# A rotation's turn moved from the projected weights onto the random matrix, in an eight-core hybrid attention block

## The chip, the cores and the metric

The program runs on the 8 cores of one Trainium2 chip. Each core computes half of the tokens of one of the four batch entries, with no traffic between cores. The metric is the device time of the slowest core, in microseconds (us), the median of several runs. TensorE is called PE below, VectorE DVE, ScalarE ACT, GpSimd POOL, SyncE SP.

## The reference

The block is four residual steps one after the other: a decaying linear attention, a feed-forward net with 4-bit weights, a second attention with random features and rotary positions, and the same net again. The change lies in the second attention alone:

```
def _rotate_half(x):
    x1, x2 = (x[..., :x.shape[-1] // 2], x[..., x.shape[-1] // 2:])
    return jnp.concatenate((-x2, x1), axis=-1)

def _softmax_kernel(x, R):
    n = jnp.sqrt(jnp.sum(x * x, axis=-1, keepdims=True))
    x = x / jnp.maximum(n, 1e-06)
    p = jnp.einsum('...d,ed->...e', x, R)
    feats = jnp.concatenate([jnp.sin(p), jnp.cos(p)], axis=-1)
    return feats / math.sqrt(F)
...
q = q * cos + _rotate_half(q) * sin
k = k * cos + _rotate_half(k) * sin
...
qp = _softmax_kernel(q, rand_matrix)
kp = _softmax_kernel(k, rand_matrix)
kv = jnp.einsum('bhsf,bhsd->bsfd', kp, v)
out = jnp.einsum('bhsf,bsfd->bhsd', qp, kv)
```

A head has 16 places. There are 16 query heads and 8 key and value heads, so the projection gives 256 + 128 columns for q and k and 128 for v. R has 8 rows, so a head of a token has 8 phases p.

## The kernel before, in words

The order of the work is written out by hand: one instruction stream for each engine, with semaphores between them. Most products are in three parts. Each operand is split into a high and a low half (names ending in `_hi` and `_lo`), and `three` (L1065 to L1070) issues high x high, high x low and low x high; a contraction over 256 takes six matmuls. Everything of the second attention is laid out for features on the 128 partitions and the core's own 256 tokens in the free dimension (`OWN`).

The stage around the change runs from the layer norm of the second attention to its phases:

- ACT writes the high half of the normalised, transposed input, `xT_hi` (L648, semaphore hi2), DVE the low half `xT_lo` (L734, lo2).
- PE projects. f counts the three tiles of 128 columns of q and k; their sums stand in the banks QK[0], QK[1] and QK[2], numbers 6, 7 and 0. The first 256 columns of a bank hold the projection, the second 256 the projection by the turned weights (columns 3 * P onward of `wb`, each head's two halves exchanged). For f = 0, `feat_by_high` (L1103, L1104) takes the eight matmuls that need only `xT_hi`, and `feat_by_low` (L1108) the four with `xT_lo`. For f = 1 and f = 2, `feat` issues 12 matmuls in a row (L1068 to L1070). The last matmul of an f raises `qk_b`.
- ACT squares the projection into `q_sq` (L652, waits for qk_b, raises q_sq). PE sums the squares over each head (`squares`, L1363: two matmuls for an f, each of which the profile shows as two records, as of any product in full fp32).
- DVE multiplies the projection with cos (L949, waits for q_sq) and the turned projection with sin, whose sign is in the table (L953), and raises `rope_parts` for each. For f = 0 and 1, POOL adds the two (L479, raises rope_pool).
- PE multiplies the result with the random matrix, `random_features` (L1375), out of `r_block`, in which R is repeated for the 8 heads of a tile, divided by two pi. For f = 0 and 1 it takes the sum that POOL made, two matmuls; for f = 2 it takes cos and sin parts as two terms of one sum, four matmuls. The last one raises `p_ready`. Between them stand `squares` and the value projection of the first token tile, `values_b(0)`, whose six matmuls write over bank 6 and so wait for rope_parts.
- DVE turns the sums of squares into reciprocal norms (L964 to L975, begun by squares_ready) with ACT's help for a root (L654). Then it multiplies the features by the norms (L981, waits for p_ready) and goes on to phases, differences, and with ACT and POOL to sines and products.

PE takes its matmuls in the order of its stream, and so does each other engine. Ahead of the stage, SP loads `wb` into `wb_f` (L369, after the first attention's weights in the same tensor were split), ACT copies it to `wb_hi` (L623) and POOL makes `wb_lo` (L453); `r_block` is made by DVE (L933) between two layer norms.

Of the kernel before, what the change touches and what calls it, by code (L numbers as in the profile page):

```python
# [24 lines left out]
P = 128  # L25
# [32 lines left out]
C2_COS, C2_SIN, C2_BLOCK_E = 0, OWN, 2 * OWN  # L58
C2_ALL = C2_BLOCK_E + HG * NE


V_BQK, V_BUP, V_BQ, V_BROT, V_SLOPE, V_SLOPE_COL, V_R = 0, 4, 12, 15, 18, 34, 36
V_ALL = V_R + NE

# [14 lines left out]
BIAS_COLS = HT // 2 * P  # L79
WB = 2 * (D + P) + P  # L80

# [17 lines left out]
def shape_constants(half):  # L99

    p = np.arange(P)
    pos, _ = orders(half)
    c = np.zeros((P, C_ALL), np.float32)
    c[:, C_IDENT:C_IDENT + P] = np.eye(P)
    dist = pos[None, :] - pos[:, None]
    c[:, C_DELTA:C_DELTA + P] = np.maximum(dist, 0)
    c[:, C_CAUSAL:C_CAUSAL + P] = dist >= 0
    c[:, C_POS:C_POS + P] = pos[None, :]
    c[:, C_BLOCK:C_BLOCK + P] = p[:, None] // HD == p[None, :] // HD
    c[:, C_HEAD:C_HEAD + HG] = p[:, None] // HD == np.arange(HG)[None, :]  # L110
# [22 lines left out]
    c2[:, C2_SIN:C2_SIN + OWN] = np.where((p % HD < NE)[:, None], -np.sin(ang), np.sin(ang))  # L133
    c2[:, C2_BLOCK_E:] = p[:, None] // HD == np.arange(HG * NE)[None, :] // NE
    return c, c2
# [16 lines left out]
def hybrid_block(nc, x, wqkv, wout, wb, wo, up_q, dn_q, lora, cols, rows, table, table2, out):  # L152
    with ExitStack() as ctx:
        def sb(name, shape, dt=F32):
            return ctx.enter_context(nc.sbuf_tensor(name, shape, dt))
# [12 lines left out]

        wb_f, wb_hi, wb_lo = sb("wb_f", [P, KT, WB]), sb("wb_hi", [P, KT, WB], F32R), sb("wb_lo", [P, KT, WB], F32R)
        qkv_f, qkv_hi, qkv_lo = (t[:, :, 0:3 * D] for t in (wb_f, wb_hi, wb_lo))  # L170
        wo_f, wo_hi, wo_lo = out_f, out_hi, out_lo
# [18 lines left out]
        q_decay, k_decay, blk_decay = sb("q_decay", [P, KT, P]), sb("k_decay", [P, H]), sb("blk_decay", [P, KT])  # L190
        r_block = sb("r_block", [P, HG, NE])

# [41 lines left out]
        for n in ("ident_in table_in x_in0 x_in1 x_in2 qkv_in0 qkv_in1 vec_in row_in lora_in up_in dn_in out_in wb_in wo_in table2_in moved_in0 moved_in1 "  # L234
# [3 lines left out]
                  "scores_ready probs_ready pv_done o_ready o_hi o_lo attn_out xb0 xb1 xb2 xb3 scores_moved probs_pool x1_ready x2_ready x2_oth "  # L238
                  "qk_b v_b_proj v_b rope_parts rope_pool q_sq squares_ready p_ready v_bias v_moved norm_chain norm_sq norm_root phase_chain phase_ready diff_dve diff_pool sin_ready sq_sin "
                  "mix_sums mix_ready prod_dve prod_pool prod_pair otr_ready spread_dve spread_act mixed_ready mixed_hi mixed_lo attn_b_out y_ready").split():  # L240
# [114 lines left out]
        def _(sp):  # L355
# [12 lines left out]
            sp.wait_ge(s["qkv_lo"], 6)  # L368
            sp.dma_start(wb_f[:], wb).then_inc(s["wb_in"], 16)  # L369
            sp.dma_start(cst2[:], table2).then_inc(s["table2_in"], 16)  # L370
# [13 lines left out]
        def _(pool):  # L384
# [318 lines left out]
        def _(dve):  # L703
# [211 lines left out]
            for t in range(2):  # L915
# [148 lines left out]
        def _(pe):  # L1064
# [301 lines left out]
            def values_b(t):  # L1366

                return tok(V_OUT[:, t * P:(t + 1) * P], xT_hi, xT_lo, tile(t), wb_hi, wb_lo, 6 * P, 7 * P)
# [10 lines left out]
            pe.wait_ge(s["r_block"], 1)  # L1379
# [68 lines left out]
def core_layout(inputs, core):  # L1448
# [10 lines left out]
    def columns(v):  # L1459
# [5 lines left out]
    wqk, bqk = np.concatenate([wq, wk], 1), np.concatenate([bq, bk])  # L1465
    turned = (np.arange(wqk.shape[1]) // HD * HD) + swap[np.arange(wqk.shape[1]) % HD]
    wo_rows = (within[:, None] * HD + np.arange(HD)[None, :]).reshape(-1)
    slopes = a["L0_attn_a_slopes"]
    cols = np.concatenate([
        columns(a["L0_attn_a_bqkv"][:2 * D]), columns(a["L0_ffn_b_up"]), columns(bqk), columns(bqk[turned]),  # L1470
        np.broadcast_to(slopes, (P, H)), columns(np.repeat(slopes, HD)), np.tile(a["L0_attn_b_rand_matrix"].T, (HG, 1))], 1)
    rows = np.concatenate([a["L0_attn_a_bqkv"][2 * D:], a["L0_attn_a_bout"], a["L0_ffn_b_down"], a["L0_attn_b_bo"], a["L0_attn_b_bv"]])
# [12 lines left out]
    for r in (R_DS, R_DS + DS_HALF):  # L1485
# [31 lines left out]
```

## Time and profile before

| | us |
|---|---|
| median of 3 runs | 121.34 |
| lowest and highest run | 121.16, 121.9 |
| the profiled execution, its own time | 121.8 |
| its span, slowest core (core 7) | 120.0 |
| spans of the eight cores | 117.7 to 120.0 |
| PE busy | 103.7 |
| DVE busy | 78.9 |
| ACT busy | 57.4 |
| POOL busy | 55.8 |

The span is from the first to the last instruction of a core; the run's own time has the start and the end of the program around it. A row of the timeline says when an instruction starts and how long it lasts; matmuls overlap in the pipeline, so the distance from one start to the next is what one costs, and the length of a row is longer than that. Where a row carries a number in brackets, the engine stood idle for so long ahead of it, with what ended the wait.

### The profile page before, as it was taken

How to read it: one execution, taken by the hardware profiler on the slowest of the kernel's cores; microseconds unless marked ns; L12 is line 12 of the kernel's file. 1: busy time of each engine (PE TensorE's matmuls, PEld its weight loads, DVE VectorE, ACT ScalarE, POOL GpSimd, SP SyncE). 2: the span in 40 equal slices, each digit the busy share in tenths (PEclk: the TensorE clock that was granted, in tenths of full speed). 3: DMA queues.
4: the chain of work that ended last, by engine and by line, in shares of the span. 5: the costliest groups of instructions: out<-in, count | busy, mean ns of one | idle time of the engine just before them, and what ended most of it. 6: DMA issues, size and time to landing. Idle time of an engine off the chain costs nothing.

```text
span 120.0 us, 2155 instructions; the slowest of 8 cores (117.7 to 120.0 us)
## 1 busy us (share of the span) xinstructions
PE 103.7 (86%) x834; PEld 87.4 (73%) x834; DVE 78.9 (66%) x178; ACT 57.4 (48%) x125; POOL 55.8 (47%) x50
## 2 busy tenths in 40 slices
PE   1900599999997999879999999999499999999990
PEld 1200298699542756469999999999399978899990
DVE  0037957496999977996638663579999766843311
ACT  4002588999991446577330323265930736223200
POOL 6000891195391999979796400522686900000000
PEclk9995557999999999999999999999958999999999
DMA  2999999960000030000000010000000000000011
GB/s 49 224 270 326 338 223 294 318 248 5 3 0 0 0 87 5 0 0 0 5 0 0 0 44 5 0 0 0 0 5 3 3 0 5 0 0 0 0 44 44
DMA packets 2762, 7.65 MB, mean 64 GB/s; under 512 B 448, under 2 KB 1088, under 8 KB 2496
## 3 DMA queue, kind: packets, MB, share of 16 engines
q1 hardware_dynamic: 2464, 6.73, 19.0%
q10 hardware_dynamic: 288, 0.79, 2.7%
q8 instruction: 6, 0.10, 0.3%
q14 instruction: 4, 0.03, 0.1%
HBM read 7.12 MB, written 0.26 MB: 62 GB/s over the span
## 4 chain that ended last, share of the span: by engine, by line
PE 73%; DVE 16%; DMA 7%; issue 2%; ACT 1%; SPq 0%; DVEq 0%
PE bank L1068 10%; PE bank L1070 10%; PE bank L1069 9%; DMA xin<-x 7%; PE bank L1413 6%; PE bank L1226 5%; PE bank L1083 3%; PE bank L1179 3%; PE bank L1077 3%; PE bank L1108 3%; DVE v_pad L303 2%; DVE rs_t L711 2%; PE bank L1124 2%; PE bank L1244 2%; PE bank L1103 2%; PE bank L1300 2%
## 5 line engine op out<-in xcount | busy, mean ns | idle before, releaser
L1068 PE MATMUL bank<-dn_hi,h_hi 128*128 128x256 f32 x40 | 11.5, 288 | 1.8 <-DVE h_lows L343 1.8
L1226 PE MATMUL bank<-q_heads,kT 128*128 128x512 f32 x24 | 12.1, 605 | 0.8 <-DVE attending L276 0.8
L1077 PE MATMUL bank<-cst,xn 128*128 128x128 f32 x22 | 5.0, 341 | 7.7 <-DVE xn L730 7.6
L1070 PE MATMUL bank<-dn_lo,h_hi 128*128 128x256 f32 x40 | 11.4, 284 | 0.0
L1069 PE MATMUL bank<-dn_hi,h_lows 128*128 128x256 f32 x40 | 11.3, 282 | 0.0
L631 ACT ACTIVATE h_hi<-bank 128x512 fp32r<-128x512 f32 x10 | 6.0, 599 | 10.9 <-PE bank L1070 9.0
L343 DVE SCALAR_TENSOR_TENSOR h_lows<-bank,h_hi 128x512 fp32r<-128x512 f32 x10 | 6.8, 687 | 6.7 <-ACT h_hi L631 6.7
L1077 PEld LDWEIGHTS bank<-cst,xn 128*128 128x128 f32 x22 | 2.8, 164 | 10.8 <-issue 6.9
L1068 PE MATMUL bank<-xT_hi,up_hi 128*128 128x256 f32 (+1 forms) x36 | 10.1, 281 | 0.0
L1069 PE MATMUL bank<-xT_hi,up_lo 128*128 128x256 f32 (+1 forms) x36 | 10.0, 279 | 0.0
L1070 PE MATMUL bank<-xT_lo,up_hi 128*128 128x256 f32 (+1 forms) x36 | 10.0, 278 | 0.0
L1068 PEld LDWEIGHTS bank<-dn_hi,h_hi 128*128 128x128 f32 x40 | 7.5, 189 | 2.0 <-DVE h_lows L343 2.0
L390 POOL TENSOR_TENSOR wb_lo<-wb_f,wb_hi 128x256 fp32r<-128x256 f32 x6 | 4.3, 742 | 9.9 <-ACT wb_hi L530 9.9
L408 POOL TENSOR_TENSOR decay<-decay,cst 128x1024 f32<-128x1024 f32 x2 | 4.8, 2392 | 8.5 <-ACT decay L554 8.5
L516 ACT ACTIVATE rs_t<-mv,eps 128x2 f32<-128x2 f32 (+1 forms) x6 | 1.8, 296 | 12.1 <-DVE mv L744 7.9
L1070 PEld LDWEIGHTS bank<-dn_lo,h_hi 128*128 128x128 f32 x40 | 7.6, 189 | 0.0
L1069 PEld LDWEIGHTS bank<-dn_hi,h_lows 128*128 128x128 f32 x40 | 7.5, 188 | 0.0
L739 DVE BATCH_NORM_STATS2 stats<-xin 128x6 f32<-128x256 f32 x4 | 1.6, 417 | 8.4 <-DMA xin<-x 8.4
L1069 PEld LDWEIGHTS bank<-xT_hi,up_lo 128*128 128x128 f32 x36 | 6.8, 190 | 0.1
L1068 PEld LDWEIGHTS bank<-xT_hi,up_hi 128*128 128x128 f32 x36 | 6.8, 189 | 0.1
L1070 PEld LDWEIGHTS bank<-xT_lo,up_hi 128*128 128x128 f32 x36 | 6.8, 190 | 0.0
L1226 PEld LDWEIGHTS bank<-q_heads,kT 128*128 128x128 f32 x24 | 3.9, 189 | 3.4 <-issue 2.7
(206 smaller groups left out, 329.0 us busy)
## 6 DMA issues: line engine op xcount, KB each, us to landing
up_f<-up_q SPq DMA_DIRECT2D x1, 1024.0 KB, 12.4
dn_f<-dn_q SPq DMA_DIRECT2D x1, 1024.0 KB, 16.9
wb_f<-wb SPq DMA_DIRECT2D x1, 896.0 KB, 9.9
wb_f<-wqkv ACTq DMA_DIRECT2D x2, 384.0 KB, 7.8
attending<-lora SPq DMA_DIRECT2D x1, 768.0 KB, 10.6
row<-rows SPq DMA_DIRECT2D x1, 576.0 KB, 14.1
xin<-x SPq DMA_DIRECT2D x2, 256.0 KB, 7.2
cst<-table SPq DMA_DIRECT2D x1, 372.5 KB, 9.3
```

What stands on the lines that cost most here:

```text
L343: dve.scalar_tensor_tensor(out=dst, in0=ps, scalar=0.0, in1=low(h_hi[:, ms, cols_]), op0=ALU.max, op1=ALU.subtract).then_inc(s[f"h_lo{k}"], 1)
L390: pool.tensor_tensor(qkv_lo[:, kt, c0:c1], qkv_f[:, kt, c0:c1], low(qkv_hi[:, kt, c0:c1]), ALU.subtract).then_inc(s["qkv_lo"], 1)
L408: pool.tensor_tensor(decay[:, sl, :], decay[:, sl, :], cst[:, C_CAUSAL:C_CAUSAL + P].unsqueeze(1).broadcast_to([P, HG, P]), ALU.mult).then ...
L631: act.activation(h_hi[:, ms, cols_], ps, ACT.Relu).then_inc(s[f"h_hi{k}"], 1)
L1068: pe.matmul(ps, a_hi, b_hi, start=start, stop=False)
L1069: pe.matmul(ps, a_lo, b_hi, start=False, stop=False)
L1070: return pe.matmul(ps, a_hi, b_lo, start=False, stop=stop)
L1077: ins = pe.transpose(features(ps)[:, kt, j * P:(j + 1) * P], xn[:, t, kt * P:(kt + 1) * P], ident)
L1083: pe.matmul(ps[:, 0:operand.shape[1]], operand[:, 0:P], operand, start=True, stop=True)
L1108: ins = pe.matmul(ps, w_hi[:, kt, c0:c0 + P], xT_lo[:, kt, cols_], start=False, stop=last and kt == KT - 1)
L1226: pe.matmul(S[i % 2][:, :], slot_keys(kT[:, g, :], sl), q_heads[:, g, h0:h0 + nh, QSLICE[sl]], start=True, stop=True).then_inc(s["scores_r ...
L1413: ins = pe.matmul(SUMS[t][g][:, 0:P], prod[t][:, c0:c0 + P], by_place, start=k == 0, stop=k == HKV - 2)
```

## The change

The turn (exchange of a head's halves, with a sign) is linear and acts on the same index over which the random matrix sums. So instead of projecting with turned weights, the kernel multiplies the plain projection with sin (no sign in the table) and sums it with a second, turned random matrix `r_turned`, whose rows are exchanged and whose signs are set by a second block mask in `table2`. The projection by turned weights goes away with its columns of `wb`, POOL's two adds go away, and the features of f = 0 and 1 are now sums of two terms as those of f = 2 were. The first eight projection matmuls of the stage are now those of f = 0 and f = 1 in two banks.

```
-WB = 2 * (D + P) + P
+WB = D + 2 * P
...
-            for f in range(2):
-                pool.wait_ge(s["rope_parts"], 2 * f + 2)
-                pool.tensor_tensor(rope[:, f, :], q_cos[:, f, :], q_sin[:, f, :], ALU.add).then_inc(s["rope_pool"], 1)
...
+            dve.scalar_tensor_tensor(out=r_turned[:], in0=vec[:, V_R_TURNED:V_R_TURNED + NE].unsqueeze(1).broadcast_to([P, HG, NE]), scalar=float(1.0 / (2.0 * np.pi)),
+                                     in1=cst2[:, C2_TURNED_E:C2_ALL].rearrange("p (h e) -> p h e", e=NE), op0=ALU.mult, op1=ALU.mult).then_inc(s["r_block"], 1)
...
-                dve.scalar_tensor_tensor(out=q_sin[:, f, :], in0=QK[f][:, OWN:2 * OWN], scalar=vec[:, V_BROT + f:V_BROT + f + 1],
+                dve.scalar_tensor_tensor(out=q_sin[:, f, :], in0=QK[f][:, 0:OWN], scalar=vec[:, V_BQ + f:V_BQ + f + 1],
...
-            feat_by_high([QK[0][:, 0:OWN], QK[0][:, OWN:2 * OWN]], wb_hi, wb_lo, [0, 3 * P], slice(0, OWN), "hi2", KT, one_bank=True)
+            feat_by_high([QK[0][:, 0:OWN], QK[1][:, 0:OWN]], wb_hi, wb_lo, [0, P], slice(0, OWN), "hi2", KT)
...
-            def random_features(f, terms, sem, n):
-
-                pe.wait_ge(s[sem], n)
-                for t in range(2):
-                    for i, term in enumerate(terms):
-                        ins = pe.matmul(FEATURES[t][:, f * 64:(f + 1) * 64], term[:, f, t * P:(t + 1) * P], r_block[:].rearrange("p h e -> p (h e)"),
-                                        start=i == 0, stop=i == len(terms) - 1)
+            def random_features(f):
+
+                for i, (term, r) in enumerate(((q_cos, r_block), (q_sin, r_turned))):
+                    pe.wait_ge(s["rope_parts"], 2 * f + 1 + i)
+                    for t in range(2):
+                        ins = pe.matmul(FEATURES[t][:, f * 64:(f + 1) * 64], term[:, f, t * P:(t + 1) * P], r[:].rearrange("p h e -> p (h e)"),
+                                        start=i == 0, stop=i == 1)
                 return ins
...
-                if f == 0:
-                    feat_by_low(QK[f][:, 0:OWN], wb_hi, 0, slice(0, OWN), last=False)
-                    feat_by_low(QK[f][:, OWN:2 * OWN], wb_hi, 3 * P, slice(0, OWN)).then_inc(s["qk_b"], 1)
+                if f < 2:
+                    feat_by_low(QK[f][:, 0:OWN], wb_hi, f * P, slice(0, OWN)).then_inc(s["qk_b"], 1)
                 else:
-                    feat(QK[f][:, 0:OWN], wb_hi, wb_lo, f * P, slice(0, OWN))
-                    feat(QK[f][:, OWN:2 * OWN], wb_hi, wb_lo, (3 + f) * P, slice(0, OWN)).then_inc(s["qk_b"], 1)
+                    feat(QK[f][:, 0:OWN], wb_hi, wb_lo, f * P, slice(0, OWN)).then_inc(s["qk_b"], 1)
                 if f:
                     squares(f - 1)
-            random_features(0, (rope,), "rope_pool", 1)
+            random_features(0)
             squares(2).then_inc(s["squares_ready"], 1)
-            random_features(1, (rope,), "rope_pool", 2)
-
-            pe.wait_ge(s["rope_parts"], 2)
+            random_features(1)
+
             values_b(0)
 
-            random_features(2, (q_cos, q_sin), "rope_parts", 6).then_inc(s["p_ready"], 1)
+            random_features(2).then_inc(s["p_ready"], 1)
```

How the instructions stand on PE ahead of the first `squares`, in the kernel before. Banks 7 and 0 take f = 1 and f = 2, bank 1 the sums of squares; `dn_f` is the tensor in which `q_sq` lies:

```order
L1068 MATMUL bank7<-xT_hi,wb_hi 128x256
L1069 MATMUL bank7<-xT_hi,wb_lo 128x256
L1070 MATMUL bank7<-xT_lo,wb_hi 128x256
L1363 MATMUL bank1<-cst,dn_f 128x8 [waits q_sq]
L1363 MATMUL bank1<-cst,dn_f 128x8
L1068 MATMUL bank0<-xT_hi,wb_hi 128x256
L1069 MATMUL bank0<-xT_hi,wb_lo 128x256
L1070 MATMUL bank0<-xT_lo,wb_hi 128x256
```

The same place in the changed kernel, whose line numbers are one higher and in which `wb_hi` is a part of `qkv_hi`:

```order
L1109 MATMUL bank6<-xT_lo,qkv_hi 128x256 [waits r_block,lo2]
L1109 MATMUL bank6<-xT_lo,qkv_hi 128x256
L1109 MATMUL bank7<-xT_lo,qkv_hi 128x256 x2
L1364 MATMUL bank1<-cst,dn_f 128x8 [waits q_sq]
L1364 MATMUL bank1<-cst,dn_f 128x8
L1069 MATMUL bank0<-xT_hi,qkv_hi 128x256
L1070 MATMUL bank0<-xT_hi,qkv_lo 128x256
L1071 MATMUL bank0<-xT_lo,qkv_hi 128x256
```

Before, the 12 matmuls of f = 1 (four times the three rows of bank 7) stood between the signal for the first square and the matmuls that wait for it. Now two matmuls of bank 7 do.

On PE between the squares of f = 1 and those of f = 2 stood the features of f = 0, before (banks 2 and 3 take the two token tiles, and POOL's sum lies in `qT`):

```order
L1363 MATMUL bank1<-cst,dn_f 128x8
L1375 MATMUL bank2<-r_block,qT 128x64 [waits rope_pool]
L1375 MATMUL bank3<-r_block,qT 128x64
L1363 MATMUL bank1<-cst,dn_f 128x8 [waits q_sq]
L1363 MATMUL bank1<-cst,dn_f 128x8
```

And in the changed kernel (the cos and sin parts lie in `up_f`):

```order
L1364 MATMUL bank1<-cst,dn_f 128x8
L1376 MATMUL bank2<-r_block,up_f 128x64 [waits rope_parts]
L1376 MATMUL bank3<-r_block,up_f 128x64
L1376 MATMUL bank2<-r_turned,up_f 128x64 [waits rope_parts]
L1376 MATMUL bank3<-r_turned,up_f 128x64
L1364 MATMUL bank1<-cst,dn_f 128x8 [waits q_sq]
L1364 MATMUL bank1<-cst,dn_f 128x8
```

Two matmuls became four, and they wait for DVE's parts in place of POOL's sum. The features of f = 1 have changed in the same way.

## Rows read from the trace of the kernel before

**Rows 1.** The page: span, and the chain that ended last by engine.

```profile
span 120.0 us, 2155 instructions; the slowest of 8 cores (117.7 to 120.0 us)
...
PE 73%; DVE 16%; DMA 7%; issue 2%; ACT 1%; SPq 0%; DVEq 0%
```

**Rows 2.** The chain in order of time (start us, length us, what), end of the stage.

```profile
79.98 0.90 PE bank L1375 x8
80.89 0.03 issue
...
80.98 0.62 DVE dn_f L981 x2
```

**Rows 3.** Timeline of PE in the stage (start us, length us, engine, line, ...).

```profile
73.64 0.64 PE L1108 MATMUL bank<-xT_lo,wb_hi 128*128 128x256 f32 x4
74.12 0.28 PE L1068 MATMUL bank<-xT_hi,wb_hi 128*128 128x256 f32 x1
...
75.54 0.51 PE L1363 MATMUL bank<-cst,dn_f 128*128 128x8 f32 x4
...
77.78 0.64 PE L1375 MATMUL bank<-r_block,qT 128*128 128x64 f32 x4
78.25 0.56 PE L1363 MATMUL bank<-cst,dn_f 128*128 128x8 f32 x4
...
79.82 1.05 PE L1375 MATMUL bank<-r_block,up_f 128*128 128x64 f32 x8
80.68 0.31 PE L1068 MATMUL bank<-xT_hi,up_hi 128*128 128x128 f32 x1
```

**Rows 4.** Timeline of ACT, the first square.

```profile
74.32 0.48 ACT L652 ACTIVATE dn_f<-bank,vec 128x256 f32<-128x256 f32 x1 [1.58 <-PE bank L1108]
```

**Rows 5.** The chain: pieces of issue, and a matmul that waited for ACT.

```profile
32.12 0.57 issue
...
98.94 0.39 ACT oT_hi L694
99.33 0.14 issue
99.47 1.19 PE bank L1124 x8
```

**Rows 6.** Timeline of DVE in the stage.

```profile
74.83 0.48 DVE L949 SCALAR_TENSOR_TENSOR up_f<-bank,vec,cst 128x256 f32<-128x256 f32 x1 [1.36 <-ACT dn_f L652]
...
78.98 0.47 DVE L953 SCALAR_TENSOR_TENSOR up_f<-bank,vec,cst 128x256 f32<-128x256 f32 x1
...
80.42 0.21 DVE L975 SCALAR_TENSOR_TENSOR rs_y<-rs_t,rs_y 128x48 f32<-128x48 f32 x1
```

**Rows 7.** Timeline of DVE around `r_block`.

```profile
65.40 0.21 DVE L933 SCALAR_TENSOR_TENSOR r_block<-vec,cst 128x64 f32<-128x64 f32 x1
...
67.19 0.42 DVE L734 TENSOR_TENSOR xT_lo<-bank,xT_hi 128x256 fp32r<-128x256 f32 x1 [0.78 <-ACT xT_hi L640]
```

**Rows 8.** Timeline of ACT around the split of `wb`.

```profile
53.03 1.80 ACT L623 ACTIVATE wb_hi<-wb_f 128x896 fp32r<-128x896 f32 x2
...
55.89 0.28 ACT L596 ACTIVATE oT_hi<-bank 128x128 fp32r<-128x128 f32 x1 [0.55 <-PE bank L1253]
```

**Rows 9.** Timeline of PE: a matmul that waited for DVE.

```profile
86.14 0.39 PE L1068 MATMUL bank<-dn_hi,h_hi 128*128 128x256 f32 x1 [1.77 <-DVE h_lows L343]
```

**Rows 10.** Stretches of core 7: PE, PEld, DVE, ACT, POOL busy, granted clock, DMA.

```profile
48.00:51.00 3.00, 2.55 (x38) 1.49 (x26) 2.73 (x7) 1.58 (x4) 2.97 (x3) 1.00 0.00 0
...
87.00:88.50 1.50, 1.50 (x12) 1.50 (x11) 1.45 (x3) 0.97 (x2) 1.45 (x1) 0.69 0.00 0
88.50:90.00 1.50, 1.50 (x9) 1.50 (x8) 1.50 (x3) 0.00 (x0) 1.22 (x3) 0.50 0.05 11
90.00:91.50 1.50, 1.50 (x11) 1.50 (x10) 1.50 (x3) 0.00 (x0) 1.30 (x2) 0.67 0.00 0
```

More of the change, by code:

```diff
@@ L58 @@
 C2_COS, C2_SIN, C2_BLOCK_E = 0, OWN, 2 * OWN
-C2_ALL = C2_BLOCK_E + HG * NE
-V_BQK, V_BUP, V_BQ, V_BROT, V_SLOPE, V_SLOPE_COL, V_R = 0, 4, 12, 15, 18, 34, 36
-V_ALL = V_R + NE
+C2_TURNED_E = C2_BLOCK_E + HG * NE
+C2_ALL = C2_TURNED_E + HG * NE
+V_BQK, V_BUP, V_BQ, V_SLOPE, V_SLOPE_COL, V_R = 0, 4, 12, 15, 31, 33
+V_R_TURNED = V_R + NE
+V_ALL = V_R_TURNED + NE
 W_BV, W_BOUT, W_BDN, W_BO, W_BVB = 0, D, 2 * D, 3 * D, 4 * D
@@ L132, in shape_constants @@
     c2[:, C2_COS:C2_COS + OWN] = np.cos(ang)
-    c2[:, C2_SIN:C2_SIN + OWN] = np.where((p % HD < NE)[:, None], -np.sin(ang), np.sin(ang))
-    c2[:, C2_BLOCK_E:] = p[:, None] // HD == np.arange(HG * NE)[None, :] // NE
+    c2[:, C2_SIN:C2_SIN + OWN] = np.sin(ang)
+    block_e = p[:, None] // HD == np.arange(HG * NE)[None, :] // NE
+    c2[:, C2_BLOCK_E:C2_TURNED_E] = block_e
+    c2[:, C2_TURNED_E:] = np.where((p % HD < NE)[:, None], 1.0, -1.0) * block_e
     return c, c2
@@ L167, in hybrid_block @@
         out_f, out_hi, out_lo = sb("out_f", [P, KT, D]), sb("out_hi", [P, KT, D], F32R), sb("out_lo", [P, KT, D], F32R)
-        wb_f, wb_hi, wb_lo = sb("wb_f", [P, KT, WB]), sb("wb_hi", [P, KT, WB], F32R), sb("wb_lo", [P, KT, WB], F32R)
-        qkv_f, qkv_hi, qkv_lo = (t[:, :, 0:3 * D] for t in (wb_f, wb_hi, wb_lo))
+        qkv_f, qkv_hi, qkv_lo = sb("qkv_f", [P, KT, 3 * D]), sb("qkv_hi", [P, KT, 3 * D], F32R), sb("qkv_lo", [P, KT, 3 * D], F32R)
+        wb_f, wb_hi, wb_lo = (t[:, :, 0:WB] for t in (qkv_f, qkv_hi, qkv_lo))
         wo_f, wo_hi, wo_lo = out_f, out_hi, out_lo
@@ L190, in hybrid_block @@
         q_decay, k_decay, blk_decay = sb("q_decay", [P, KT, P]), sb("k_decay", [P, H]), sb("blk_decay", [P, KT])
-        r_block = sb("r_block", [P, HG, NE])
+        r_block, r_turned = sb("r_block", [P, HG, NE]), sb("r_turned", [P, HG, NE])
         with nc.sbuf_tensor("xin", [P, SLOTS + 1, D], F32) as xin:
@@ L238, in hybrid_block @@
                   "scores_ready probs_ready pv_done o_ready o_hi o_lo attn_out xb0 xb1 xb2 xb3 scores_moved probs_pool x1_ready x2_ready x2_oth "
[L239 removed]
+                  "qk_b v_b_proj v_b rope_parts q_sq squares_ready p_ready v_bias v_moved norm_chain norm_sq norm_root phase_chain phase_ready diff_dve diff_pool sin_ready sq_sin "
                   "mix_sums mix_ready prod_dve prod_pool prod_pair otr_ready spread_dve spread_act mixed_ready mixed_hi mixed_lo attn_b_out y_ready").split():
@@ L368, in _ @@
             sp.wait_ge(s["qkv_lo"], 6)
-            sp.dma_start(wb_f[:], wb).then_inc(s["wb_in"], 16)
+            sp.dma_start(wb_f, wb).then_inc(s["wb_in"], 16)
             sp.dma_start(cst2[:], table2).then_inc(s["table2_in"], 16)
@@ L933, in _ @@
             dve.scalar_tensor_tensor(out=r_block[:], in0=vec[:, V_R:V_R + NE].unsqueeze(1).broadcast_to([P, HG, NE]), scalar=float(1.0 / (2.0 * np.pi)),
-                                     in1=cst2[:, C2_BLOCK_E:C2_ALL].rearrange("p (h e) -> p h e", e=NE), op0=ALU.mult, op1=ALU.mult).then_inc(s["r_block"], 1)
+                                     in1=cst2[:, C2_BLOCK_E:C2_TURNED_E].rearrange("p (h e) -> p h e", e=NE), op0=ALU.mult, op1=ALU.mult).then_inc(s["r_block"], 1)
+            dve.scalar_tensor_tensor(out=r_turned[:], in0=vec[:, V_R_TURNED:V_R_TURNED + NE].unsqueeze(1).broadcast_to([P, HG, NE]), scalar=float(1.0 / (2.0 * np.pi)),
+                                     in1=cst2[:, C2_TURNED_E:C2_ALL].rearrange("p (h e) -> p h e", e=NE), op0=ALU.mult, op1=ALU.mult).then_inc(s["r_block"], 1)
             dve.wait_ge(s["xb1"], 1)
@@ L1366, in values_b @@
             def values_b(t):
-                return tok(V_OUT[:, t * P:(t + 1) * P], xT_hi, xT_lo, tile(t), wb_hi, wb_lo, 6 * P, 7 * P)
-            def random_features(f, terms, sem, n):
-                pe.wait_ge(s[sem], n)
-                for t in range(2):
-                    for i, term in enumerate(terms):
-                        ins = pe.matmul(FEATURES[t][:, f * 64:(f + 1) * 64], term[:, f, t * P:(t + 1) * P], r_block[:].rearrange("p h e -> p (h e)"),
-                                        start=i == 0, stop=i == len(terms) - 1)
+                return tok(V_OUT[:, t * P:(t + 1) * P], xT_hi, xT_lo, tile(t), wb_hi, wb_lo, 3 * P, 4 * P)
@@ L1377, in random_features @@
+            def random_features(f):
[4 more added lines that the diff above has]
+                                        start=i == 0, stop=i == 1)
                 return ins
-            pe.wait_ge(s["r_block"], 1)
+            pe.wait_ge(s["r_block"], 2)
@@ L1465, in core_layout @@
     wqk, bqk = np.concatenate([wq, wk], 1), np.concatenate([bq, bk])
-    turned = (np.arange(wqk.shape[1]) // HD * HD) + swap[np.arange(wqk.shape[1]) % HD]
     wo_rows = (within[:, None] * HD + np.arange(HD)[None, :]).reshape(-1)
@@ L1469, in core_layout @@
     cols = np.concatenate([
-        columns(a["L0_attn_a_bqkv"][:2 * D]), columns(a["L0_ffn_b_up"]), columns(bqk), columns(bqk[turned]),
-        np.broadcast_to(slopes, (P, H)), columns(np.repeat(slopes, HD)), np.tile(a["L0_attn_b_rand_matrix"].T, (HG, 1))], 1)
+        columns(a["L0_attn_a_bqkv"][:2 * D]), columns(a["L0_ffn_b_up"]), columns(bqk),
+        np.broadcast_to(slopes, (P, H)), columns(np.repeat(slopes, HD)), np.tile(a["L0_attn_b_rand_matrix"].T, (HG, 1)),
+        np.tile(a["L0_attn_b_rand_matrix"].T[swap], (HG, 1))], 1)
     rows = np.concatenate([a["L0_attn_a_bqkv"][2 * D:], a["L0_attn_a_bout"], a["L0_ffn_b_down"], a["L0_attn_b_bo"], a["L0_attn_b_bv"]])
@@ L1491, in core_layout @@
         "wqkv": by_rows(a["L0_attn_a_Wqkv"]), "wout": by_rows(a["L0_attn_a_Wout"]),
-        "wb": by_rows(np.concatenate([wqk, wqk[:, turned], a["L0_attn_b_Wv"].T], 1)),
+        "wb": by_rows(np.concatenate([wqk, a["L0_attn_b_Wv"].T], 1)),
         "wo": by_rows(a["L0_attn_b_Wo"].T[wo_rows]),
```

1 line of the change is left out of this document (removed).

## The prediction, made before the changed kernel was timed

> **What bounds the kernel now.** I read the page first. Three quarters of the chain that ended last is PE [rows 1], but that is a mean over stages, so the question is what ends last in the one stage that changes. Next comes the chain in order of time there: the eight records of the last random features end at 80.89 and 0.09 us later DVE starts the multiplication by the norms (L981) [rows 2]. So the stage ends with PE. DVE's own row before that, the end of its norm chain, closes at 80.42 + 0.21 = 80.63 [rows 6]: DVE is only 0.35 us behind PE as a bound, and has to move too if the stage is to get shorter. Then the timeline of PE from 73.64 to 80.68: none of its rows carries a wait in brackets, so PE works without a gap, and each matmul taken out there makes the stage shorter, as long as the order that is left makes nothing wait [rows 3].
>
> **What is removed.** For f = 1 the kernel issued 12 matmuls in a row, from 74.12 to 75.54: 1.42 us, 0.118 each [rows 3]. The turned six of them go, and the plain six move into the first block, into the places that the turned six of f = 0 leave; so that block of 12 stays as long as it was and these 12 places go altogether. Of the 12 of f = 2 the turned six go: 6 x 0.118 = 0.71. Together 18 matmuls, 2.13 us, all on the path.
>
> POOL's two adds go too. PE has no wait ahead of the features that read them [rows 3], so alone they are worth nothing. The smaller `wb` shortens ACT's two copies, 1.80 us together [rows 8], but ACT's next row but one waits 0.55 us for PE [rows 8]: what is saved becomes more of that wait. I put it at nothing.
>
> **What is added.** Two second terms of two matmuls, for f = 0 and f = 1. The row of f = 2 before, four matmuls in eight records, is the same work: from 79.82 to 80.68, 0.86 us for eight records; the four of f = 0 took 0.47, from 77.78 to 78.25, which doubled is 0.94 [rows 3]. I take 0.86, the row of the same form, and keep 0.94.
>
> So a record of 64 columns costs 0.108 us here, nearly what one of 256 does [rows 3]. The Trainium skill (TensorE: Matmul & The Clock Gate, section "Back-to-back issue gap") states for a matmul by itself at full clock columns / 2.4 GHz + 2.5 ns, and that in a stream of loads and matmuls both set the spacing. By the first formula, an estimate from that page, a record would cost 0.029 us, the eight 0.23, and the sum below would be 0.63 us better; the measured 0.108 disagrees with it and decides.
>
> DVE makes `r_turned` behind `r_block`, a row of 0.21 us [rows 7]. It delays the next residual by at most that, and behind the residual DVE waits 0.78 us for ACT [rows 7]: hidden, cost nothing; without that cover 0.21.
>
> **The wait that appears.** This is the dear part. `squares` of f = 0 waits for ACT's square, which waits for the projection of f = 0. Before, 1.42 us of other matmuls lay between. Now two do.
>
> - The four matmuls of `xT_lo` start at 73.64 and end their places at 74.12, 0.12 each [rows 3]. ACT's square began at 74.32, after the fourth [rows 4]. Now f = 0 is done with the second, 0.24 earlier: the square starts at 74.08, lasts 0.48 [rows 4] and ends at 74.56.
> - A matmul that waited for ACT started 0.14 us of issue after ACT's end [rows 5]: 74.70.
> - PE is free at 74.12. It stands idle for 0.58 us, and behind the waiting instruction, on the same engine, stand the six matmuls of f = 2, which could run but must not pass it. That they don't pass is seen where PE idled 1.77 us for DVE [rows 9] though two warm-up products that wait for nothing came after that block.
>
> The trace of before has no such wait, so it is bounded: with no issue time it is 0.44; with 0.57, the longest piece of issue in the chain [rows 5], it is 1.01. A wait below nothing is excluded. I take 0.58, as its 0.14 is a row of the same pair of engines.
>
> **Do the other waits hold?** The squares of f = 2, which begin the norm chain, move by -2.13 + 0.58 + 0.43 (the extra four records of f = 0 come ahead of them) = -1.12. The norm chain then ends at 79.51, while the features end the stage at 80.98 - 0.69 = 80.29: 0.78 us to spare. The cos part of f = 0 starts 0.51 after its square did, 74.83 against 74.32 [rows 4, 6], now at 74.59, its sin part 0.4 later; both are ready by 75.5, and PE comes to these features at 76.2 (the wait's end, two blocks of squares, six matmuls). The sin part of f = 2 started at 78.98 [rows 6] behind the first step of the norm chain, which moves by 1.12, so it is done near 78.3, and PE wants it at 79.5. None of these binds.
>
> **The sum.** -2.13 + 0.86 + 0.58 = -0.69 us. Bounds: -2.13 + 0.86 + 0.44 = -0.83, and -2.13 + 0.94 + 1.01 = -0.18. Behind L981 every engine waits for another's work of the same stage or for DVE's, so the whole rest of the program should move by the same amount. The profiled execution took 121.8 us (span 120.0 us [rows 1]); the sum makes it 121.11. The median of the runs shown, 121.34, lies 0.46 below it, so the forecast for the median is 121.34 - 0.69 = 120.65. A measurement of this kernel tells about 1%, 1.2 us, from no change: the change is likely too small for that.
>
> **Rivals.**
>
> 1. The new wait costs nothing, since ACT's square comes early enough or PE finds work. Then -2.13 + 0.86 = -1.27, 120.07. For it: nothing in the trace of before measures the wait at this place. Against: ACT's square alone is 0.48 us long and PE has 0.24 us of matmuls to cover it [rows 3, 4].
> 2. The stage's end passes to DVE, whose norm chain was only 0.35 us early [rows 2, 6]. If the squares or the chain behind them did not move, the gain would stop at 0.35: 120.99. For it: the small distance. Against: the squares of f = 2 stand behind what was removed, and DVE's first step waits for them alone.
> 3. It becomes slower. The one place is the same wait, and the price is TensorE's clock. After PE had idled 1.77 us [rows 9] the granted clock fell: it was 0.69, 0.50 and 0.67 in the three stretches from 87.0 to 91.5, where 1.00 is 2.4 GHz and 0.50 is 1.2 GHz [rows 10]. If the 0.58 us of idling brought such a fall into the 5.6 us of gapless matmuls that follow, the work lost would be (0.31 + 0.50 + 0.33) x 1.5 = 1.71 us, and the sum -0.69 + 1.71 = +1.02: 122.36. It decides from 0.69 / 0.5 = 1.4 us at the lower level on. Against it: from 48 to 51 PE was busy 2.55 of 3 us, a like pause, at a granted clock of 1.00 [rows 10].
>
> On the third: the Trainium skill (TensorE: Matmul & The Clock Gate, section "HAM oscillation — how this bites in real kernels") states that pauses in the matmul stream send the clock back to the lower level and that the next matmuls then start slow. The fall after the 1.77 us agrees, the full clock with the pause between 48 and 51 does not.
>
> **How the numbers follow.** Forecast, PE bounds the stage and the wait is within its bounds: 0.72. Rival 1, or a part of it that brings the gain past 1 us: 0.14. Rival 2, or the gain lost in a wait I don't see: 0.08. Rival 3: 0.06. The likeliest's own range is 120.5 to 121.2 (the bounds -0.83 and -0.18); rival 1 at 120.07 and rival 2 at 120.99 are to be held, and the runs of before lie from 0.2 below to 0.6 above their median, so the range for the time is 119.9 to 121.6. Rival 3 lies outside it. Faster by over 1% is below 120.13: rival 1 (0.14) and a little of the forecast's spread: 0.16. Slower by over 1% is above 122.55: the worse half of rival 3 and a little of what I don't see, 0.05. The rest, 0.79, is within 1%.
>
> **What would show it.** In the changed profile: 12 fewer places of 0.118 us ahead of the first squares, and six fewer of f = 2; a wait of about 0.58 us in brackets on the first squares, released by ACT's square; 0.86 us for each set of eight records of features; DVE's multiplication by the norms released by PE, with the end of DVE's norm chain about 0.8 us ahead of it; from the first projection matmul of the stage to L981's successor 0.69 us less, and the same distance as before from there to the end. I am wrong if the wait is under 0.4 or over 1.0 us, if another row of the stage carries a wait, if the granted clock leaves 1.00 in the stage, or if the distance from that multiplication to the end changes by more than 0.2 us.

## The result and the profile after

On one chip, 20 runs of each kernel: the changed kernel took 122.94 us in the median (121.22 to 123.78), the kernel before 121.38 (120.79 to 122.14). The medians stand as 1.013 to 1. The ratio with its interval is 1.0066 [1.0034, 1.0098]; it leaves disturbed runs out, and most runs of the changed kernel are counted among those because of a clock fall that is its own, so here the medians of all runs are given too. The change made the kernel slower. The forecast was 120.65 us in a range of 119.9 to 121.6: the time lies above the range, on the side of rival 3.

The first look goes to the spans and granted clocks of the cores in the profiled execution of the changed kernel:

```profile
core 0: 117.0 us, clock 0.971
...
core 4: 118.1 us, clock 1.000
core 5: 120.4 us, clock 0.957
core 6: 116.4 us, clock 0.971
core 7: 121.3 us, clock 0.916
```

Cores 5 and 7 are the longest. Next to the page. [Rows 1] now reads as follows; the PEclk line gives the granted clock in 40 slices of 3.03 us, the stage lies in the 24th to the 28th:

```profile
span 121.3 us, 2134 instructions; the slowest of 8 cores (116.4 to 121.3 us)
...
PEclk9995557999999999999999999855599999999999
...
PE 67%; DVE 21%; DMA 7%; issue 2%; ACT 1%; SPq 0%; DVEq 0%
```

The fall to half the clock begins in the middle of the stage that was changed. To see what it costs I measured two distances on every core of both kernels: the stage, from the start of the first projection matmul (L1103 before, L1104 after) to the start of the multiplication by the norms (L981, L982), and the rest, from there to the start of the last residual row.

```
                        stage, us                 rest, us
before, all 8 cores     8.33 to 8.37              36.40 to 36.44
after, six cores        7.70 to 7.71              36.39 to 36.44
after, cores 5 and 7    9.74 and 9.76             36.43 and 36.44
```

So the forecast's -0.69 is there, as -0.65, on the cores that keep their clock, and the rest is unchanged as forecast. On the other two the stage became 1.4 longer than before. The metric is the slowest core. The profiled core 7 spans 121.3 us against 120.0 [rows 1]: 1.3 of the 1.4.

The timeline of PE in the stage on core 7 answers to [rows 3] and [rows 9]:

```profile
73.52 0.63 PE L1109 MATMUL bank<-xT_lo,qkv_hi 128*128 128x256 f32 x4
74.49 0.61 PE L1364 MATMUL bank<-cst,dn_f 128*128 128x8 f32 x4 [0.33 <-ACT dn_f L651]
74.96 0.37 PE L1069 MATMUL bank<-xT_hi,qkv_hi 128*128 128x256 f32 x1
...
75.75 0.51 PE L1364 MATMUL bank<-cst,dn_f 128*128 128x8 f32 x4
76.12 0.64 PE L1376 MATMUL bank<-r_block,up_f 128*128 128x64 f32 x4
76.59 0.61 PE L1376 MATMUL bank<-r_turned,up_f 128*128 128x64 f32 x4
77.04 0.56 PE L1364 MATMUL bank<-cst,dn_f 128*128 128x8 f32 x4
77.46 0.86 PE L1376 MATMUL bank<-r_block,up_f 128*128 128x64 f32 x4
78.11 1.06 PE L1376 MATMUL bank<-r_turned,up_f 128*128 128x64 f32 x4
78.93 0.45 PE L1069 MATMUL bank<-qkv_hi,xT_hi 128*128 128x128 f32 x1
```

The new wait stands where it was forecast, released by ACT's square [rows 4, 5]. The four matmuls ahead of it end their places at 74.00 (0.12 each), so PE stood 0.49 us; the 0.33 in brackets is counted from the modelled end of the last matmul. The four records of squares behind the pause take 0.47 us, to 74.96; the next four, without one, 0.37. The eight records of features of f = 0 take 0.92 (76.12 to 77.04). Up to here the row is as forecast. Then four records of f = 1 that take 0.48 on another core take 0.65, and the four after them 0.82, to 78.93.

The same rows on core 0, which kept its clock:

```profile
75.17 0.64 PE L1376 MATMUL bank<-r_block,up_f 128*128 128x64 f32 x4
75.65 0.61 PE L1376 MATMUL bank<-r_turned,up_f 128*128 128x64 f32 x4
76.07 0.31 PE L1069 MATMUL bank<-qkv_hi,xT_hi 128*128 128x128 f32 x1
```

The windows of core 7 (start and end, then busy us and count of PE, PEld, DVE, ACT and POOL, granted clock, DMA) show the clock itself, as [rows 10] did:

```profile
74.00:75.50 1.50, 1.17 (x10) 1.01 (x9) 1.03 (x3) 0.80 (x2) 0.00 (x0) 1.00 0.00 0
75.50:77.00 1.50, 1.50 (x16) 1.50 (x15) 1.11 (x3) 0.48 (x1) 0.00 (x0) 1.00 0.00 0
77.00:78.50 1.50, 1.50 (x12) 1.50 (x12) 0.86 (x4) 0.60 (x2) 0.00 (x0) 0.74 0.00 0
78.50:80.00 1.50, 1.50 (x9) 1.50 (x9) 0.82 (x4) 1.13 (x2) 0.00 (x0) 0.50 0.00 0
...
86.00:87.50 1.50, 1.50 (x8) 1.50 (x9) 1.50 (x3) 1.44 (x4) 1.04 (x2) 0.50 0.00 0
87.50:89.00 1.50, 1.50 (x13) 1.50 (x13) 1.36 (x4) 1.47 (x3) 0.66 (x1) 0.84 0.00 0
```

The pause lies in the first of these. Then PE is busy throughout at 1.00, 2.4 GHz, until about 77.7; from there to about 88 (0.16 x 1.5 / 0.5 = 0.48 us of the last window) it works at 0.50, 1.2 GHz, without a gap. Only the part up to 82.26, where PE ends the stage, costs time: the rest is as long on the fallen cores as on the others.

The end of the stage on DVE, core 7, and the same on core 0, answering to [rows 2] and [rows 6]:

```profile
79.21 0.21 DVE L976 SCALAR_TENSOR_TENSOR rs_y<-rs_t,rs_y 128x48 f32<-128x48 f32 x1
82.26 0.62 DVE L982 TENSOR_TENSOR dn_f<-bank,rs_y 128x192 f32<-128x192 f32 x2 [2.84 <-PE bank L1376]
```

```profile
76.92 0.21 DVE L976 SCALAR_TENSOR_TENSOR rs_y<-rs_t,rs_y 128x48 f32<-128x48 f32 x1
77.93 0.62 DVE L982 TENSOR_TENSOR dn_f<-bank,rs_y 128x192 f32<-128x192 f32 x2 [0.80 <-PE bank L1376]
```

The norm chain is 0.80 us early on core 0 (0.78 was forecast) and 2.84 on core 7: 2.04 more, the price of the fall on a core, and the difference of the two stages (9.75 - 7.70 = 2.05).

How often does it happen? A trace shows one execution of a kernel, but every run lists the span of each core. A core whose span is above what an unfallen core reaches is counted as fallen; the span doesn't say in which stage. For the kernel before that bound is 120.25 us, and for each other kernel it is shifted by the difference of the unfallen stage. Spans over 122.9, which the kernel before shows as well, are left out. Starts differ by some 3 us between cores, so a fallen core that began early isn't counted: the counts are lower bounds, to be compared with each other, and can be far too low (in the profile of experiment 7 all eight cores fell, and two of their spans are over its bound). Before: 5 of 460 core executions in the runs made beside the experiments (2 of 223 beside 1 to 4, none of 118 beside 5 to 8, 3 of 119 beside 9 to 11). After: 39 of 160. One in four of a core's executions means that most runs have at least one such core among eight (1 - 0.76^8 = 0.89 if they fall independently; counted, 18 of 20).

### The profile page after: what moved, and what is told of

Read it like the earlier page. It is cut to its first block, busy times and chain, and to the rows that moved or that the text cites. A ratio compares the mean times of both kernels' runs of the same rounds, so it can differ in the third digit from the quotient of the medians.

```text
span 121.3 us, 2134 instructions; the slowest of 8 cores (116.4 to 121.3 us)
## 1 busy us (share of the span) xinstructions
PE 106.4 (88%) x824; PEld 89.6 (74%) x824; DVE 78.2 (64%) x179; ACT 56.8 (47%) x125; POOL 52.5 (43%) x48
## 4 chain that ended last, share of the span: by engine, by line
PE 67%; DVE 21%; DMA 7%; issue 2%; ACT 1%; SPq 0%; DVEq 0%
PE bank L1069 9%; PE bank L1070 9%; PE bank L1071 9%; DMA xin<-x 7%; PE bank L1227 5%; PE bank L1376 3%; PE bank L1180 3%; PE bank L1411 3%; PE bank L1109 3%; DVE v_pad L306 2%; PE bank L1084 2%; DVE rs_t L710 2%; PE bank L1078 2%; DVE xn L729 2%; PE bank L1125 2%
## 5 line engine op out<-in xcount | busy, mean ns | idle before, releaser
L1069 PE MATMUL bank<-xT_hi,up_hi 128*128 128x256 f32 (+1 forms) x36 | 10.7, 296 | 0.0
L1070 PE MATMUL bank<-xT_hi,up_lo 128*128 128x256 f32 (+1 forms) x36 | 10.6, 295 | 0.0
L1071 PE MATMUL bank<-xT_lo,up_hi 128*128 128x256 f32 (+1 forms) x36 | 10.6, 294 | 0.0
L393 POOL TENSOR_TENSOR qkv_lo<-qkv_f,qkv_hi 128x256 fp32r<-128x256 f32 x6 | 4.3, 743 | 9.5 <-ACT qkv_hi L529 9.5
L1069 PEld LDWEIGHTS bank<-dn_hi,h_hi 128*128 128x128 f32 x40 | 8.1, 202 | 0.0
L1070 PEld LDWEIGHTS bank<-dn_hi,h_lows 128*128 128x128 f32 x40 | 8.0, 201 | 0.0
L1069 PEld LDWEIGHTS bank<-xT_hi,up_hi 128*128 128x128 f32 x36 | 7.4, 206 | 0.1
L1070 PEld LDWEIGHTS bank<-xT_hi,up_lo 128*128 128x128 f32 x36 | 7.4, 205 | 0.1
L1071 PEld LDWEIGHTS bank<-xT_lo,up_hi 128*128 128x128 f32 x36 | 7.4, 205 | 0.0
L306 POOL TENSOR_TENSOR v_pad<-dn_f 128x512 f32<-128x512 f32 x1 | 1.7, 1664 | 12.9 <-DVE dn_f L989 12.9
```

Source lines behind the costliest of these rows:

```text
L306: return e.tensor_tensor(difference_of(t, k0, k1), phase[:, t, 0:128].rearrange("p (h e) -> p h e", e=NE).unsqueeze(1).broadcast_to([P, n, ...
L393: pool.tensor_tensor(qkv_lo[:, kt, c0:c1], qkv_f[:, kt, c0:c1], low(qkv_hi[:, kt, c0:c1]), ALU.subtract).then_inc(s["qkv_lo"], 1)
L1069: pe.matmul(ps, a_hi, b_hi, start=start, stop=False)
L1070: pe.matmul(ps, a_lo, b_hi, start=False, stop=False)
L1071: return pe.matmul(ps, a_hi, b_lo, start=False, stop=stop)
```

## The experiments

Two theories stood at first: that the new pause itself brings the fall (rival 3 as it was put), and that the narrow work around it does, the 8-column squares and 64-column features, which now follow each other with fewer 256-column matmuls between them. Each count below is core executions over the bound.

**1. Take the pause away.** The projection of f = 2 goes ahead of the first squares:

```
-                if f:
-                    squares(f - 1)
+            squares(0)
+            squares(1)
```

> The changed kernel with the projection of f = 2 issued ahead of the first squares, so that PE has 0.71 us of matmuls to lay over the wait of 0.49 us. Stage means the time from the first projection matmul to the multiplication by the norms: 8.3 to 8.4 us on all cores before, 7.7 on six cores of the changed kernel and 9.7 on the two whose clock fell in it. Theory A, the pause at the first squares brings the fall: no core falls in the stage, the stage is about 7.2 us on all eight, time 1.0% below before. Theory B, the long run of few-column matmuls (squares and features) with fewer 256-column ones between brings it, pause or not: one to four of eight cores still fall, the stage is 9 us or more there, time 0 to 1% above before.

Measured: 121.41 us (12 runs; before 121.49), ratio 0.9992 [0.9961, 1.0023]. The stage is 7.09 to 7.11 on all eight cores of the profile, none of which fell, so the pause and the 0.10 us that the squares behind it took longer were worth 0.60 us. But the time is not 1.25 us below the kernel before. By the spans falls are fewer, 8 of 93, yet in 7 of 12 runs some core is over the bound. The pause has a part in the falls and isn't all of it.

**2. Put a pause into the kernel before.** The squares of f = 0 are drawn in behind the third matmul of f = 1:

```
+                        if f == 1 and kt == 0:
+                            squares(0)
```

> The kernel before, with the first squares drawn forward behind the third matmul of f = 1, so that PE waits there for about 0.47 us as in the changed kernel, while all 36 projection matmuls stay. Theory A (the pause): some cores, one to four of eight, fall in the stage; the stage is 8.8 us on the others and over 10 on those; time 1 to 2% above before. Theory B (the few-column run): no core falls, the stage is 8.8 us on all, time 0.4% above before.

Measured: 122.07 us (12 runs), ratio 1.003 [0.9997, 1.0064]; stage 8.80 to 8.84, that is 0.47 longer, the pause and the slower squares behind it; 0 of 92 over the bound. Its row on core 0, for the form of the wait:

```profile
73.56 0.28 PE L1070 MATMUL bank<-xT_lo,wb_hi 128*128 128x256 f32 x1
74.06 0.61 PE L1363 MATMUL bank<-cst,dn_f 128*128 128x8 f32 x4 [0.22 <-ACT dn_f L652]
```

A pause of 0.38 us (74.06 less 73.56 and 0.12) brings no fall, where 256-column matmuls stand on both sides. It is 0.11 shorter than the one in the changed kernel; experiment 6 keeps that one as it is. If that brings no fall either, rival 3 as it was put, the pause alone, is out.

**3 and 4. Fill the pause, with wide work and with narrow work.** The changed kernel, with idle products ahead of the first squares, which add work and leave the rest alone:

```
+                if f == 1:
+                    for _ in range(4):
+                        pe.matmul(QK[2][:, 0:OWN], wb_hi[:, 0, 0:P], xT_hi[:, 0, 0:OWN], start=True, stop=True)
```

```
+                if f == 1:
+                    for _ in range(3):
+                        pe.matmul(QK[2][:, 0:HG], ident, head_mask, start=True, stop=True)
```

Wide (256 columns):

> The changed kernel with four idle 256-column matmuls (0.47 us, into a bank that is written afresh later) ahead of the first squares, so that the pause is filled with wide work. Both theories: fewer falls, as there is no pause and more columns; on cores without a fall the stage is 7.7 us as in the changed kernel. Theory A: none of eight falls, time 0.4 to 0.6% below before. Theory B: fewer than without, but some may stay, time between 0.5% below and 0.7% above before.

Narrow (8 columns):

> The changed kernel with three idle 8-column products in full fp32 (six records of about 0.09 us) in the same place, so that PE is busy through the pause but with few columns. Theory A, if what counts is that PE stands still: no falls, time 0.4 to 0.6% below before. Theory B, if what counts is columns: falls as in the changed kernel, one to four of eight cores, stage of 9.7 us there, time 0.7 to 1.3% above before.

Measured, wide: 121.08 us (12 runs), ratio 0.9951 [0.9917, 0.9984], 1 of 93, stage 7.69 to 7.73. Narrow: 122.6 us (6 runs, no ratio), 9 of 44, in three of the six runs; stage 7.76 to 7.78 on all eight cores of the profile, none of which fell. In both the pause is filled. Wide idle work ends nearly all falls and gives what the sum of the prediction gave, -0.6 us; narrow idle work leaves the falls at one in five. What fills the pause makes the difference, not that it is filled.

**5. Move other work out of the stage.** As 1, and the value projection of the first token tile goes behind the features of f = 2:

```
-            values_b(0)
-
             random_features(2).then_inc(s["p_ready"], 1)
...
+            values_b(0)
```

> The changed kernel with the projection of f = 2 ahead of the first squares and, as well, the value projection of the first token tile moved behind the last features, next to that of the second tile. It takes 0.70 us out of the stage, and six matmuls of 128 columns out of the few-column run. On a core whose clock does not fall the stage is then 7.10 - 0.70 = 6.4 us, bounded by PE and DVE's norm chain nearly alike, against 8.35 before. Theory B (few columns over the stretch, whatever the cause): the share of core executions that fall is at most that of the run with f = 2 first (8 of 93), as the features keep the array busier than the value projection; time 1.2 to 1.8% below before. Theory A': any shortening here brings the fall back: no faster than that run, 0 to 0.5% below before.

Measured: 120.1 us (6 runs; before 121.51), ratio 0.9832 [0.9781, 0.9883]; stage 6.42 to 6.45, rest 36.42 to 36.45; 3 of 48. It is faster than both kernels. The stage lost another 0.68 and the six matmuls, which now run behind it, cost nothing there, as the rest is the same.

**6. Leave the pause, widen the squares.** The changed kernel with the head mask taken 64 columns wide, so each square's product writes 64 columns, of which 8 are read; DVE reads the sums in another order:

```
-                    ins = pe.matmul(T[1][:, 24 * t + f * HG:24 * t + (f + 1) * HG], q_sq[:, f, t * P:(t + 1) * P], head_mask, start=True, stop=True)
+                    c0 = (2 * f + t) * HG
+                    ins = pe.matmul(T[1][:, c0:c0 + 64], q_sq[:, f, t * P:(t + 1) * P], cst[:, C_HEAD:C_HEAD + 64], start=True, stop=True)
```

> The changed kernel with the pause left in and the sums of squares taken with 64 columns in place of 8 (the other 56 columns are overwritten or not read), the same twelve records. Theory B (columns): the share of core executions that fall goes from 39 of 160 to under 1 in 20; the stage is 7.8 to 7.9 us; time 0.3 to 0.5% below before. Theory A (the pause alone): 20 to 25% fall as in the changed kernel, time 0.7 to 1.3% above before.

Measured: 121.0 us (10 runs), ratio 0.9952 [0.9925, 0.9978]; stage 7.69 to 7.70 on all cores, 0 of 75. The pause is where it was (core 0):

```profile
72.17 0.64 PE L1110 MATMUL bank<-xT_lo,qkv_hi 128*128 128x256 f32 x4
73.14 0.66 PE L1366 MATMUL bank<-cst,dn_f 128*128 128x64 f32 x4 [0.33 <-ACT dn_f L651]
```

0.49 us again (73.14 less 72.17 and 0.48), and the wider records take the same 0.47. With the same pause, the width of the squares alone makes the difference between 39 of 160 and none of 75, and rival 3 as it was put is out. The 56 columns added are nearly all zeros (53 of them hold a single 1), so they bring columns and hardly any data.

**7, 8 and 11. Bring the fall into the kernel before, without a pause.** Idle products behind the squares of f = 1, where PE has no gap: six of 8 columns, nine of 256, and six of 64:

```
+            for _ in range(6):
+                pe.matmul(S[0][:, 0:HG], ident, head_mask, start=True, stop=True)
```

```
+            for _ in range(9):
+                pe.matmul(S[0][:, 0:OWN], wb_hi[:, 0, 0:P], xT_hi[:, 0, 0:OWN], start=True, stop=True)
```

```
+            for _ in range(6):
+                pe.matmul(S[0][:, 0:64], ident, cst[:, C_HEAD:C_HEAD + 64], start=True, stop=True)
```

8 columns:

> The kernel before with six idle products of 8 columns in full fp32 (twelve records, about 1.1 us) between the squares of f = 1 and the features of f = 0; nothing pauses and nothing is removed. Theory B: the few-column run is now as long as in the changed kernel or longer, so cores fall in the stage: 10 to 40% of the core executions, stage of 9.4 us without and over 11 us with a fall, time 2 to 3% above before. Theory A: no pause, no fall; stage 9.4 us, time 0.9% above before.

256 columns:

> The kernel before with nine idle matmuls of 256 columns (about 1.1 us) in the same place. Both theories: no core falls, the stage is 9.4 us on all, time 0.9% above before. It is the measure for the run with the few-column products, which takes as long.

64 columns:

> The kernel before with six idle full-fp32 products ahead of the features of f = 0, as in the run with idle 8-column products, but each 64 columns wide: the same instructions at the same place, only wider. Theory (columns count): the undisturbed stage is the same 9.4 to 9.7 us as with idle 256-column products, far fewer cores fall in the stage (0 to 3 of 8 in the profile where all 8 fell), and the ratio is near 1.012 (1.009 to 1.016). Rival (it is the full-fp32 form or the added instructions that bring the fall, not their width): all or nearly all cores fall again, stage 10.4 to 11.5 us, ratio 1.02 or more.

Measured, with the stages of the eight cores of the profile:

```
idle products     median, us (runs)   ratio                      stage, us
six of 8          124.64 (6)          1.0224 [1.0184, 1.0264]    10.36 to 11.54, all fallen
nine of 256       123.04 (6)          1.0120 [1.0093, 1.0147]    9.39 to 9.44, none fallen
six of 64         122.92 (4)          1.0114 [1.0055, 1.0173]    9.67 to 9.71; one core fallen, 10.74
```

The timeline and the windows of core 0 with the 8-column products:

```profile
74.91 1.49 PE L1391 MATMUL bank<-cst 128*128 128x8 f32 x12
76.25 0.64 PE L1375 MATMUL bank<-r_block,qT 128*128 128x64 f32 x4
...
77.14 1.03 PE L1375 MATMUL bank<-r_block,qT 128*128 128x64 f32 x4
```

```profile
74.30:75.80 1.50, 1.50 (x17) 1.50 (x15) 0.48 (x1) 0.47 (x1) 1.41 (x2) 1.00 0.00 0
75.80:77.30 1.50, 1.50 (x15) 1.50 (x15) 0.00 (x0) 0.00 (x0) 0.00 (x0) 0.98 0.00 0
77.30:78.80 1.50, 1.50 (x8) 1.50 (x9) 1.41 (x6) 1.22 (x2) 0.00 (x0) 0.50 0.00 0
```

And with the 64-column products, core 0:

```profile
76.55 1.53 PE L1391 MATMUL bank<-cst 128*128 128x64 f32 x12
77.91 0.61 PE L1375 MATMUL bank<-r_block,qT 128*128 128x64 f32 x4
```

```profile
77.40:78.90 1.50, 1.50 (x16) 1.50 (x15) 0.00 (x0) 0.00 (x0) 0.00 (x0) 1.00 0.00 0
78.90:80.40 1.50, 1.50 (x16) 1.50 (x15) 1.37 (x6) 1.18 (x2) 0.00 (x0) 1.00 0.00 0
```

With the 8-column products PE is busy for 1.50 of every 1.50 us and its clock falls all the same, 1.00 ahead of 75.80, 0.98 to 77.30 and 0.50 from there. The same instructions at the same place, equally long (1.34 and 1.36 us for 12 records), only wider, let seven of eight cores keep their clock. By the spans the runs with 8 columns have 15 of 45 over their bound (with the unfallen stage of the 64-column products, which take as long), those with 256 none of 47 and those with 64 none of 32. Experiments 7 and 8 ran on one chip and 11 on another, that of 1 to 4 and 9; there 4 against 3 and 1 against 9 show the same for narrow against wide work. The ratio with the 256-column products is a little more than their 1.06 us of stage gives (1.06 / 121.5 = 0.0087, below the interval's 0.0093); the rest of that I have not settled.

**9 and 10. Both causes away.** The kernels of 1 and of 5 with the wide squares of 6; their edits are those shown.

> The changed kernel with the projection of f = 2 ahead of the first squares (no pause) and the sums of squares as products of 64 columns instead of 8. Theory (too few columns streamed in that stretch bring the fall; the pause and the 8-column squares are both part of it): the undisturbed stage stays at 7.10 us, and the falls that the kernel with the features first still had (8 of 93 core executions) go: under 2 of 93. The time is then the whole 1.25 us below the kernel before, ratio 0.990 (0.986 to 0.993), where the features first alone gave 0.999. Rival (the remaining falls have nothing to do with the squares): 5 to 12 of 93 core executions are over the threshold again and the ratio is within 0.996 to 1.002.

> The kernel with the features first and the value projection later, with 64-column squares. Theory: the stage stays at 6.43 us, the 3 of 48 core executions over the threshold become under 2 of 90, and the ratio to the kernel before is 0.984 minus nothing to 0.004: 0.980 to 0.984, with the longest runs near 119.9 instead of above 121. Rival (the falls that are left are not the squares'): 4 to 9 of 90 over the threshold, and the ratio stays at 0.983 to 0.987.

Measured: 9 took 120.5 us (12 runs; before 121.53), ratio 0.9893 [0.9856, 0.993], stage 7.09 to 7.11, 1 of 88. Against experiment 1 the stage is the same to 0.02 us and the ratio is 0.010 lower: what was missing there was the falls that the narrow squares still brought. 10 took 119.71 us (6 runs), ratio 0.9843 [0.9795, 0.989], stage 6.42 to 6.44, 1 of 48. It is no better than 5 within the intervals, so between these two the squares' width is not shown to matter. In 10 the end of the stage has passed to DVE, as these rows of DVE show (core 1), in which the multiplication by the norms, L983, carries no wait for PE:

```profile
78.95 0.21 DVE L977 SCALAR_TENSOR_TENSOR rs_y<-rs_t,rs_y 128x48 f32<-128x48 f32 x1
79.23 0.62 DVE L983 TENSOR_TENSOR dn_f<-bank,rs_y 128x192 f32<-128x192 f32 x2
```

The chain ends at 79.16 and L983 starts 0.07 later. That is what rival 2 feared, 1.9 us further on. In 5 the two are level: on core 1 PE's last features end at 78.30, DVE's chain at 78.27.

## Why the prediction was wrong

- **What bounds the stage**: as put. PE's last features release the multiplication by the norms on every core, and DVE's chain is 0.80 early where 0.78 was worked out.
- **Removed and added**: the 18 matmuls are gone. The second terms took on core 0 0.92 and 0.90 us for the sets of f = 0 and 1, where the sets before took 0.48 and 0.44; together 0.90 against 0.86.
- **The wait**: 0.49 against 0.58. ACT's square began 0.20 us behind the second matmul, as worked out, but PE followed ACT's end with 0.04 us of issue, not 0.14:

```profile
73.96 0.48 ACT dn_f L651
74.44 0.04 issue
```

  A cost that was not foreseen made up for it: the four records of the first squares took 0.47, 0.10 more than those of the kernel before (0.37). The pause itself does not bring it: in experiment 3, where PE worked until 0.01 us ahead of them, they took 0.47 as well. In both, the load of their weights (PEld) starts with the first record, at 72.20 and at 72.84 on core 0, where in the kernel before it started 0.11 ahead of it (73.90 against 74.01).
- **The sum**: -2.13 + 0.90 + 0.49 + 0.10 = -0.64, measured -0.65. The rest of the program moved by the same amount. POOL's adds, `r_turned` and the smaller `wb` were put at nothing; no run tries them alone, but the sum leaves no room for them. Experiments 3 and 6 give this sum as a time: ratio 0.995, -0.6 us.
- **The step that failed** is the weighing of rival 3. It had the place, the price (1.71 us forecast, 2.05 measured) and the point from which it decides, and got a chance of 0.06; the sum of the forecast has no term for the clock, that is nothing, where the runs show 2.05 us on a core that falls. Two things in it were wrong. First, what speaks against it was read off one core in one execution, from 48 to 51 us, where products of 256 and 512 columns follow the pause, while the time is that of the slowest of eight: a fall in one of four core executions is a fall in 18 of 20 runs. Second, it asked about the pause alone. The pause is neither enough nor needed: with wide squares the same pause brings no fall (experiment 6), a shorter one between 256-column matmuls brings none either (experiment 2), and 8-column products without any pause bring it on all eight cores (experiment 7). In the changed kernel both come together, and taking either away ends most of it (8 of 93 with the projection of f = 2 in place of the pause, none of 75 without the narrow squares, one of 88 without both), unless 8-column products take the place of the pause (9 of 44, experiment 4).

The working never asked what the removed matmuls did besides taking time. All 18 were 256 columns wide and stood in blocks between products of 8 and 64 columns; 12 of the places were those that kept the first squares from waiting.

The Trainium skill (TensorE: Matmul & The Clock Gate, section "A second HAM failure mode: psum-queue depth-cycling") tells of a kernel in which small idle gaps between groups of matmuls let the clock swing between its two levels. Experiment 1 agrees with it in part, as fewer cores fell without the gap; experiment 7 differs, as the clock fell there on all eight cores with PE busy for 1.50 of 1.50 us, and the measurement decides.

What stays open: why some cores fall and others with the same rows don't, in one execution (the stages of cores 0 and 7 are the same to 0.02 us until 77.46 on core 7), and whether the 64-column features have a part: they stand in all these kernels, and with 64-column products before them one core of eight still fell (experiment 11). The falls of experiments 1 and 4 are known from spans alone.

## What to carry to other kernels

Before matmuls are removed from a stage, read what is left around the gap: a stretch of products with few columns, or one with a pause among such products, may cost PE half its clock, as here, and with it more than the removed work was worth (2.05 us against 0.65). Where a product is narrow, try it wider: 64 columns took the time of 8 here. Look at the granted clock of all cores over several runs, since with eight cores a rare fall is a common time, and put an independent block of matmuls into a new wait, which is worth the wait too.

## What the runs showed of the hardware

- A full-fp32 record of 8 columns and one of 64 take the same place in the stream: 12 in 1.34 and in 1.36 us, 0.112 and 0.113 each. The Trainium skill (TensorE: Matmul & The Clock Gate, section "Back-to-back issue gap") gives one figure for 1 to 64 columns, about 60 cycles, by an estimate from that page 0.025 us at 2.4 GHz. That the width makes no difference agrees with these rows; the size does not, and the measurement decides.
- Once down, the clock stayed at 0.50 for 10.2 us on cores 5 and 7 of the changed kernel, with PE busy without a gap, and for as long in each of the nine falls in the profiles of experiments 7 and 11. On core 7 the work was matmuls of 128 columns, with features between them, from 78.93 on, and 256-column ones from 85.79; the clock was back at 1.00 from about 88.
- A fall need not cost anything: six of eight cores in the profile of the kernel before fell to 0.50 some 14 to 15 us behind the stage's start, for 3.4 us, and their rest is 36.40 to 36.44 where the two that did not fall have 36.42 and 36.44.
